# The end of a pipelined group loop in an order of its own, and a weight split moved between engines

## The edit

The last two rounds are replaced by one list, DRAIN, of steps with their group, which every engine follows with the steps it has. In it the scatter of the group before the last stands behind tok of the last group, the router product of that group behind both halves of f2, and hr of that group ahead of n4 of the last. The last group (NG-1) gets its own hrow (in the space of late) and its own idx, and its steps no longer wait for the scatters before. W2 is split in another order (SPLIT): ACT copies five experts after its part of f1, two when the second half of f2 is filled, one after the last h4; VectorE makes all eight differences, two ahead of its f2a, three behind it, one behind the last tok and two behind the plan. GpSimd makes none. The pad rows are stored half by SyncE and half by ACT. The first two loads of w1 are issued as soon as the plan is ready, ahead of the waits for pads, scatters and stores and ahead of the row loads.

```diff
+DRAIN = [("D.h3", NG - 1), ("C.h4", NG - 2), ("C.tok", NG - 2), ("D.f1a", NG - 1), ("D.f1b", NG - 1), ("C.hf", NG - 2),
+         ("D.f1c", NG - 1), ("D.f1d", NG - 1), ("D.f2a", NG - 1), ("D.f2b", NG - 1), ("D.r3", NG - 1), ("C.lg", NG - 2),
+         ("C.hr", NG - 2), ("C.ge", NG - 2), ("D.n4", NG - 1), ("C.rk", NG - 2), ("C.h4", NG - 1), ("C.tok", NG - 1),
+         ("C.scat", NG - 2), ("C.hf", NG - 1), ("C.lg", NG - 1), ("C.ge", NG - 1), ("C.hr", NG - 1), ("C.rk", NG - 1),
+         ("C.scat", NG - 1)]
+SPLIT = [0, 1, 2, 3, 6, 4, 5, 7]
...
+        hrow_last = late[:, 64:64 + TT * TOPK * DX].rearrange("p (n k d) -> p n k d", n=TT, k=TOPK)
...
+        def drain(steps, then={}):
+            for s, i in DRAIN:
+                if s in steps:
+                    steps[s](i)
+                    if (s, i) in then:
+                        then[s, i]()
...
+        def pad_rows(engine, parts):
+            engine.wait_ge(sem("pads_ready"), 1)
+            for e in parts:
+                r = engine.value_load(padi[0:1, e:e + 1], min_val=0, max_val=NE * CAP - P)
+                engine.dma_start(rows_in[bass.ds(r, P), :], zrow).then_inc(sem("padded"), 16)
... SyncE
-                                 .then_inc(sem("w2_loaded"), 16)
+                                 .then_inc(sem(f"w2_loaded{e // 4}"), 16)
-            for e in range(NE):
-                r = sp.value_load(padi[0:1, e:e + 1], min_val=0, max_val=NE * CAP - P)
-                sp.dma_start(rows_in[bass.ds(r, P), :], zrow).then_inc(sem("padded"), 16)
+            pad_rows(sp, range(0, NE // 2))
             sp.wait_ge(sem("plan_ready"), 1)
+            load_tile(0, 0)
+            load_tile(1, 1)
             sp.wait_ge(sem("padded"), 16 * NE)
             sp.wait_ge(sem("scattered"), 16 * NG * TT * TOPK)
             sp.wait_ge(sem("x_stored"), 16 * NG)
             load_rows(0, 0)
             load_rows(1, 1)
-            load_tile(0, 0)
-            load_tile(1, 1)
... every engine
-            rounds(steps, NG + 1, "DC")
-            rounds(steps, NG + 2, "C")
+            drain(steps)
... TensorE
-            pe.wait_ge(sem("w2_parted"), NE - 2)
-            pe.wait_ge(sem("w2_parted_by_pool"), 2)
+            pe.wait_ge(sem("w2_parted"), NE)
... ACT
-            rounds(steps, NG + 2, "C", {"C.h4": high2})
+            def high2_behind_f2():
+                act.wait_ge(*ua.filled(NG + 1, "g1"))
+                high2(SPLIT[5:7])
+            steps["D.f2b"] = lambda i: high2_behind_f2()
+            drain(steps, {("D.f1d", NG - 1): lambda: high2(SPLIT[0:5]), ("C.h4", NG - 1): lambda: high2(SPLIT[7:8])})
+            pad_rows(act, range(NE // 2, NE))
... VectorE
-            rounds(steps, NG + 2, "C", {"C.tok": lambda: low2(0), "C.hf": lambda: low2(1), "C.lg": lambda: low2(2)})
+            steps["D.f1d"] = lambda i: low2(0) or low2(1)
+            drain(steps, {("D.f2a", NG - 1): lambda: low2(2) or low2(3) or low2(4), ("C.tok", NG - 1): lambda: low2(5)})
...
-            for e in range(3, NE - 2):
-                low2(e)
+            for n in range(6, NE):
+                low2(n)
... GpSimd
-            def low2():
-                for e in range(NE - 2, NE):
-                    part_e = slice(e * FC, (e + 1) * FC)
-                    g.wait_ge(sem("w2_high"), e + 1)
-                    g.tensor_tensor(w2low[:, part_e, :], w2all[:, part_e, :], w2high[:, part_e, :].bitcast(F32), ALU.subtract)
-            rounds(steps, NG + 2, "C", {"C.tok": low2})
```

More of the change, by code:

```diff
@@ L277, in build @@
         posk = sb("posk", [P, TOPK, TT, NE])
-        idx = sb("idx", [P, TT, TOPK], U32)
+        idx, idx_last = (sb(n, [P, TT, TOPK], U32) for n in ("idx", "idx_last"))
         cnt = sb("cnt", [P, NE])
@@ L437, in rounds, with hrow_of, idx_of @@
                         then[s]()
+        def drain(steps, then={}):
[4 more added lines that the diff above has]
+                        then[s, i]()
+        def hrow_of(i):
+            return hrow_last if isinstance(i, int) and i == NG - 1 else hrow
+        def idx_of(i):
+            return idx_last if isinstance(i, int) and i == NG - 1 else idx
         def added(k):
@@ L593, in _ @@
             sp.dma_start(b2rows[:, :, :], t["L3_cond_exp_b2"].partition_broadcast(P)).then_inc(sem("b2_loaded"), 16)
-            sp.wait_ge(sem("pads_ready"), 1)
-            for e in range(NE):
-                r = sp.value_load(padi[0:1, e:e + 1], min_val=0, max_val=NE * CAP - P)
-                sp.dma_start(rows_in[bass.ds(r, P), :], zrow).then_inc(sem("padded"), 16)
[L598 to L601, removed]
+            pad_rows(sp, range(0, NE // 2))
             def load_tile(t_, k):
@@ L612, in load_rows @@
                 sp.dma_start(xs[:, k, :], rows_in[bass.ds(r, P), :]).then_inc(sem(f"xs_loaded{k}"), 16)
+            sp.wait_ge(sem("plan_ready"), 1)
+            load_tile(0, 0)
+            load_tile(1, 1)
+            sp.wait_ge(sem("padded"), 16 * NE)
+            sp.wait_ge(sem("scattered"), 16 * NG * TT * TOPK)
+            sp.wait_ge(sem("x_stored"), 16 * NG)
             load_rows(0, 0)
             load_rows(1, 1)
-            load_tile(0, 0)
-            load_tile(1, 1)
             sp.wait_ge(sem("info_kept"), 1)
@@ L1223, in c_hr @@
             def c_hr(i):
-                if not (isinstance(i, int) and i == 0):
+                if not (isinstance(i, int) and i in (0, NG - 1)):
                     act.wait_ge(sem("scattered"), 16 * TT * TOPK * i)
@@ L1228, in c_hr @@
                     for k in range(TOPK):
-                        last = acts(hrow[:, 2 * n:2 * n + 2, k, 0:D], ub.bank(f"hr{n}").rearrange("p (a d) -> p a d", a=2),
+                        last = acts(hrow_of(i)[:, 2 * n:2 * n + 2, k, 0:D], ub.bank(f"hr{n}").rearrange("p (a d) -> p a d", a=2),
                                     ACT.Copy)
@@ L1365, in _, with high2 @@
             rounds(steps, NG, "BDC")
[L1366 to L1371, removed]
+            def high2(experts):
+                for e in experts:
+                    act.wait_ge(sem(f"w2_loaded{e // 4}"), 64)
                     acts(w2high[:, e * FC:(e + 1) * FC, :], w2all[:, e * FC:(e + 1) * FC, :], ACT.Copy)\
                         .then_inc(sem("w2_high"), 1)
-            rounds(steps, NG + 2, "C", {"C.h4": high2})
+            def high2_behind_f2():
[4 more added lines that the diff above has]
+            pad_rows(act, range(NE // 2, NE))
             bank8 = lambda k: (PA if k < 4 else PB)[:, k % 4, :]
@@ L1588, in c_ge @@
                 after(tt(gd[:, :], gp[:, :], ge[:, :], ALU.mult), "gate_step", 4 * i + 3)
-                if not (isinstance(i, int) and i == 0):
+                if not (isinstance(i, int) and i in (0, NG - 1)):
                     wait_apart(v, sem("scattered"), 16 * TT * TOPK * i)
                 for k, a in enumerate((gp, gd)):
-                    cp(hrow[:, :, k, D:D + 1], tok[:, :].unsqueeze(2))
-                    cp(hrow[:, :, k, D + 1:DX], a[:, :].unsqueeze(2))
+                    cp(hrow_of(i)[:, :, k, D:D + 1], tok[:, :].unsqueeze(2))
+                    cp(hrow_of(i)[:, :, k, D + 1:DX], a[:, :].unsqueeze(2))
                 after(ts(tok[:, :], tok[:, :], float(GT), None, ALU.add), "gate_step", 4 * i + 4)
@@ L1608, in c_rk @@
                 after(last, "rank_step", 3 * i + 3)
-                if not (isinstance(i, int) and i == 0):
+                if not (isinstance(i, int) and i in (0, NG - 1)):
                     wait_apart(v, sem("scattered"), 16 * TT * TOPK * i)
-                cp(idx[:, :, :], slot[:, :, :]).then_inc(sem("idx_ready"), 1)
+                cp(idx_of(i)[:, :, :], slot[:, :, :]).then_inc(sem("idx_ready"), 1)
             steps = {"A.ex": a_ex, "A.up": a_up, "A.r1": a_r1, "A.s2": a_s2, "A.n2": a_n2,
@@ L1918, in _, with low2 @@
             rounds(steps, NG, "BDC")
-            rounds(steps, NG + 1, "DC")
-            def low2(e):
+            def low2(n):
+                e = SPLIT[n]
                 part_e = slice(e * FC, (e + 1) * FC)
-                v.wait_ge(sem("w2_high"), e + 1)
+                v.wait_ge(sem("w2_high"), n + 1)
                 tt(w2low[:, part_e, :], w2all[:, part_e, :], w2high[:, part_e, :].bitcast(F32), ALU.subtract)\
                     .then_inc(sem("w2_parted"), 1)
-            rounds(steps, NG + 2, "C", {"C.tok": lambda: low2(0), "C.hf": lambda: low2(1), "C.lg": lambda: low2(2)})
+            steps["D.f1d"] = lambda i: low2(0) or low2(1)
+            drain(steps, {("D.f2a", NG - 1): lambda: low2(2) or low2(3) or low2(4), ("C.tok", NG - 1): lambda: low2(5)})
             v.wait_ge(*ub.read(NG + 1, "rk"))
@@ L2082, in c_scat @@
                     for k in range(TOPK):
-                        g.indirect_dma_start(out=rows_in, out_offset=bass.IndirectOffsetOnAxis(ap=idx[:, n, k:k + 1], axis=0),
-                                             in_=hrow[:, n, k, :], in_offset=None).then_inc(sem("scattered"), 16)
```

(11 more changed lines are left out.)

## The program it belongs to

```python
h = layernorm(x) * ln_g + ln_b
h = (h - h.mean(1)) * rsqrt(h.var(1) + 1e-08)      # over the tokens of a sequence
h = h * gamma[:, None, :] + beta[:, None, :]        # gamma, beta by the sequence's subject
probs = softmax(h @ router_w)
gates, idx = top_k(probs, 2);  gates = gates / gates.sum(-1)
hid  = relu(einsum('nd,edf->nef', h, exp_w1) + exp_b1)       # 8 experts, 256 -> 1024
eout = einsum('nef,efd->ned', hid, exp_w2) + exp_b2          # 1024 -> 256
out  = x + einsum('ned,ne->nd', eout, combine)               # combine: gates at idx
```

## Where the time went without the edit

| What | before |
|---|---|
| time, median of 3 runs | 1514.42 us (1514.39 to 1519.97) |
| the profiled execution: its time / its span | 1514.43 us / 1512.6 us |
| busy: PE, DVE, ACT, POOL | 1244.1, 853.0, 626.3, 551.4 us |
| PE busy from 900 to 950 us | 36.3 us |
| PE busy from 950 to 1010 us | 8.67 us |
| granted TensorE clock from 950 to 1010 us | 0.50 |
| first product of the expert loop | 1014.25 us |

### One profiled run, no edit

One profiled execution on the slowest core, in us unless ns is written; L12 is line 12 of the kernel. 1 busy time (PEld: TensorE's weight loads), 2 busy tenths in 40 slices (PEclk: granted clock), 3 DMA queues, 4 the chain that ended last, 5 costly groups with the idle time before them and its releaser, 6 DMA issues.

```text
span 1512.6 us, 33342 instructions
## 1 busy us (share of the span) xinstructions
PE 1244.1 (82%) x9974; PEld 1047.6 (69%) x9975; DVE 853.0 (56%) x2148; ACT 626.3 (41%) x1338; POOL 551.4 (36%) x638
## 2 busy tenths in 40 slices
PE   3698783476989998989898888139999999999993
PEld 3687783254666665657575655129999999999993
DVE  6677773344558576675848462655454454454451
ACT  3355541143646473727373633513333333333331
POOL 4577781222314251524243412622233233233231
PEclk9899996588999999999899998559999999999997
DMA  7311114011303030302121015146666666666664
GB/s 175 90 43 48 40 46 101 4 44 27 71 1 85 19 95 9 92 12 83 28 70 42 29 63 203 70 123 203 207 196 187 206 196 187 206 199 185 206 199 131
DMA packets 152217, 159.57 MB, mean 105 GB/s; under 512 B 81248, under 2 KB 130904, under 8 KB 151960
## 3 DMA queue, kind: packets, MB, share of 16 engines
q1 hardware_dynamic: 133160, 133.09, 28.9%
q0 software_dynamic: 13616, 17.78, 5.7%
q10 hardware_dynamic: 5376, 7.87, 1.8%
HBM read 130.97 MB, written 31.92 MB: 108 GB/s over the span
## 4 chain that ended last, share of the span: by engine, by line
PE 62%; DVE 11%; POOL 4%; issue 4%; ACT 3%; DMA 1%; SPq 1%; POOLq 0%; DVEq 0%; ACTq 0%
PE banks_b L1075 13%; PE banks_a L644 11%; PE banks_a L1062 9%; PE banks_b L1062 8%; PE banks_a L820 5%; PE banks_a L727 3%; PE banks_b L644 2%; PE banks_b L765 2%; PE banks_b L836 2%; PE banks_b L752 1%; DVE more L1559 1%; ACT early L1110 1%; POOL rows_in L2083 1%; PE banks_a L1050 1%; PE banks_b L744 1%
## 5 line engine op out<-in xcount | busy, mean ns | idle before, releaser
L1075 PE MATMUL banks_b<-w2high,hid_h 128*128 x568 | 166.5, 293 | 0.0
L1075 PE MATMUL banks_b<-w2high,hid_l 128*128 x568 | 160.5, 283 | 0.0
L1075 PE MATMUL banks_b<-w2low,hid_h 128*128 x568 | 160.4, 282 | 0.0
L1110 ACT ACTIVATE hid<-banks_a,b1c 128x128 f32<-128x128 f32 x288 | 82.4, 369 | 183.7 <-PE banks_a L1062 183.7
L1110 ACT ACTIVATE hid<-banks_b,b1c 128x128 f32<-128x128 f32 x280 | 80.1, 368 | 150.2 <-PE banks_b L1062 150.2
L1062 PE MATMUL banks_a<-xsT,w1slot 128*128 128x128 f32 x1152 | 136.0, 277 | 3.3 <-DMA w1slot<-L_cond_exp_w 3.3
L2182 POOL DMA_INDIRECT sums<-ys,idxc x71 | 117.1, 1649 | 56.0 <-POOL idxc L2179 51.3
L1062 PEld LDWEIGHTS banks_a<-xsT,w1slot 128*128 128x128 f32 x1152 | 133.3, 194 | 3.6 <-issue 3.6
L1062 PE MATMUL banks_b<-xsT,w1slot 128*128 128x128 f32 x1120 | 130.8, 275 | 0.0
L1062 PEld LDWEIGHTS banks_b<-xsT,w1slot 128*128 128x128 f32 x1120 | 128.2, 192 | 0.0
L820 PE MATMUL banks_a<-late,wff 128*128 128x512 f32 x256 | 123.9, 641 | 1.5 <-ACT early L1110 1.5
(11 more groups left out here) (378 smaller groups left out, 2991.0 us busy)
## 6 DMA issues: line engine op xcount, KB each, us to landing
w1slot<-L_cond_exp_w SPq DMA_DIRECT2D x71, 1024.0 KB, 4.9
early<-fside_Bx16xSxS SPq DMA_DIRECT2D x64, 256.0 KB, 4.0
xs<-rows_in SPq DMA_DIRECT2D x71, 129.0 KB, 4.5
w2raw<-L_cond_exp_w SPq DMA_DIRECT2D x8, 1024.0 KB, 12.3
r_ins<-x SPq DMA_DIRECT2D x72, 64.0 KB, 2.1
early<-x1n SPq DMA_DIRECT2D x8, 512.0 KB, 3.9
sums<-xres SPq DMA_DIRECT2D x8, 512.0 KB, 4.4
x1n<-xmT ACTq DMA_DIRECT2D x36, 64.0 KB, 2.0
```

The lines of the kernel that those rows point to most:

```text
L1075: last = mm(bank8(6 + k)[:, 0:D], h[:, k, f, :], w[:, bass.ds(e * FC + f, 1), :].rearrange("p a n -> p (a n)"), start=(f + n == 0), stop=( ...
L1110: return nc.scalar.activation(out, src, func, **kw)
```

## Timing with the edit

Faster: a run takes 0.89% less time than it did.

The changed kernel takes 1501.53 us (median of 4 runs, 1501.2 to 1501.64) where the kernel before took 1514.91 us beside it; the ratio is 0.9911, 95% interval 0.9896 to 0.9926, so it is 13.4 us faster. The profiled execution has a span of 1499.2 us (1512.6 us before). Busy times hardly move: PE 1244.4, DVE 848.1, ACT 625.9, POOL 544.6 us. The granted TensorE clock from 950 to 1000 us is 0.54, and the expert loop starts at 1001.59 us instead of 1014.25 us (both from the chain of waits; the timeline after has its first product 0.2 us earlier, beside the last turn of rows).

What follows compares the result with a forecast made beforehand. From 900 to 1014 us the last token group's dependent chain was taken to bound the kernel. Savings of 8.1, 8.8 and 3.7 us sum to 20.6 us, plus perhaps 1 to 2 us from TensorE: 1493 us, range 1487 to 1500 us.

Steps and rivals of the forecast that it cites:

- a chain of queueing: From 900 to 1014 us: dependent steps of the last token group bound the kernel, two pieces of them only queueing.
- the sum: Total over the last group's chain: 8.1 us at the power, 8.8 us at the product, 3.7 us at w1, 20.6 us.
- gives the last group buffers of its own: Part of the change freeing the last group's chain from queueing; no cost was set against it.
- the early w1 load: Before the first expert tile: w1 lands at 1014.1 us, rows are ready at 1010.4 us; loading earlier saves 3.7 us.
- VectorE's scale product: After the last group's power: 8.94 us beside GpSimd's two W2 subtractions; taking these off GpSimd saves 8.8 us.
- GpSimd's power: After the last group's variance: it waits behind eight scatters of the group before; putting them behind it saves 8.1 us.
- The subtraction that moved: One 2.29 us W2 subtraction leaves the chain before ranking, one enters after the variance, contending with the power; these cancel.
- TensorE's new order: Transposes of h4 in a gap, router product behind f2: may give 1 to 2 us, partly lost before the last normalisation.
- The copies of W2: ACT's two copies of 1.82 us, ahead of the last normalisation, lose part of TensorE's 1 to 2 us.
- The next limit: At the end of the last group's chain: GpSimd's sixteen scatters in a row limit next, near the same moment.
- The way to a slower kernel: If W2 halves land late, eight copies and six subtractions, 28.3 us, stand in the chain; the time is 1522 us.

## Review

### Why the prediction was wrong

The direction was right: a chain of queueing, and not TensorE or traffic, bounded the end of the group loop. The size was not: 21.4 us were forecast (1514.42 to 1493 us) and 13.4 us measured, and 1501.53 us lies above the range of 1487 to 1500 us. The step that failed is the sum, which charged nothing for the last group's own buffers ("gives the last group buffers of its own"), where they cost about 5 us, and counted the early w1 load at its full 3.7 us, where it brought nothing. Together, 8.8 us, these two terms cover the 8.0 us that are missing. The miss of the range is narrow: run again on another chip, the changed kernel took 1499.09 us where the kernel before took 1514.57 us, nearly the same ratio (0.9907 against 0.9911).

- **The main cause of the gain** is the chain of the last group, 17.7 us shorter from the first load of W2, which is issued ahead of all that was reordered, to the first product of the expert loop. In it, VectorE's scale product, which had waited out two W2 subtractions on GpSimd, fell from 8.93 us to 0.17 us, 8.8 us as forecast. With these two subtractions put back on GpSimd alone the product and the step behind it took 8.9 us again and the kernel 1506.42 us, 0.32% more by the ratios to the kernel before. The second part is GpSimd's power (which turns the variance into a reciprocal standard deviation), no longer queued behind eight scatters: from the variance to the end of the power 5.0 us instead of 11.1 us. These 6.1 us are the 8.1 us forecast, less the 1.9 us by which the power itself grew beside a W2 subtraction; that growth was forecast apart (below). With the scatters alone put back ahead of the power, the first product came 4.5 us later in the trace, and the time was 1504.36 us, with an interval (ratio 0.9914 to 0.9959) that does not by itself tell it from the changed kernel.
- **The lost 5.07 us** lie ahead of all that was reordered. The new 32-byte index buffer moves every buffer behind it by 32 bytes, by the layout from byte 40704 (a multiple of 256) to 40736 for the one that takes the attention bias. The 256 KB bias loads, in pieces of 256 bytes, went from a median of 3.9 us to 5.4 us, and the first W2 load from 899.45 to 904.52 us. Most of the delay arises at the eight bias loads of the first group, and there the chain of waits runs through them: from the first of them to the second load of x1n behind them 18.2 us instead of 14.8 us. With the index buffer cut from a free space instead, the loads took 4.0 us, the W2 load came at 899.43 us and the kernel took 1495.15 us, inside the range forecast. With the 32 bytes added to the kernel before, and nothing else, it was 3.9 us slower (ratio 1.0026, 1.0016 to 1.0035), which is the surer price, as single traces differ by some us ahead of the W2 load. A page of the Trainium skill bears on this, DMA: Bandwidth & Descriptors, section How a descriptor splits into AXI transactions: a descriptor's transactions start at multiples of 256 bytes, so one that starts off such a multiple begins with a transaction from the multiple below it. By that rule a 256-byte piece needs two transactions where it needed one; the page speaks of what a transaction reads, and the bias loads write into the shifted buffer. The trace agrees for the pieces of 256 bytes (3.9 to 5.4 us) and for the stores out of a shifted buffer in pieces of 1 KB (4.4 to 5.9 us), but not for loads into one in pieces of 1 KB (3.9 to 4.0 us).
- **The early w1 loads** were forecast to bring 3.7 us and brought nothing. The first product stopped waiting for w1, but the two 1 MB loads ran beside the last scatters: the loads themselves took a median of 10.7 us instead of 5.9 us to land, and the last scatter landed after 6.85 us instead of 3.56 us. With the loads put back behind the rows it landed after 2.44 us, and the kernel took 1499.66 us beside 1499.09 us for the changed one on the same chip.
- **The subtraction that moved**, one of W2 that leaves the chain ahead of the ranking while another enters it beside the power, did cancel, as forecast: 2.2 us left the ranking, and the power, run beside a subtraction of 2.28 us, took 4.88 instead of 2.94 us.
- **TensorE's new order** was forecast at 1 to 2 us, partly lost. f2, the second product of the feed-forward block, was read to its end 2.2 us earlier, but ACT began the last normalisation only 2.7 us after its inputs were ready (951.55 to 954.23 us), because the row copies (2.07 us), a table load (1.28 us) and the gate exponential stand ahead of it now. The variance came 0.6 us earlier in all. The copies of W2, which the prediction named as well, did not hold it up: they ended at 949.82 us, and ACT then waited 0.92 us for TensorE.
- **The next limit**, GpSimd's sixteen scatters in a row, was forecast near the same moment, and there it is: GpSimd ended the first eight at 977.46 us and sat idle for 1.53 us until the last group's indices came (0.30 us stand between any two scatters). By these numbers, an estimate, a chain made shorter between the power and the indices by more than about 1.2 us would have gained no more.
- **The way to a slower kernel**, 28.3 us of W2 splitting on the chain, did not come: seven of ACT's copies ended by 949.82 us beside or right behind f2, and the products for f2 were read within 0.5 us of being ready. Those 0.5 us, in which VectorE ended a subtraction, are all that the splitting added ahead of the last normalisation.

### What to carry to other kernels

A new buffer is not free even when no one waits for it: where buffers are laid out one behind the other, look at the start addresses of all that follow, and compare a stretch that the change does not touch; if that moved, find out why first. When two in-order engines share work, price a step not by its length but by what the other engine runs beside it. And a load that is issued earlier to leave the chain should be checked against the transfers that are still on the chain.

### What the runs showed of the hardware

Transfers of the same packets and bytes took 21.1% instead of 14.5% of the DMA engines' time once the buffers lay 32 bytes further, by the layout off a multiple of 256. Only this one shift was tried, so the runs do not tell which multiple is needed, and not why the 1 KB loads are spared.

A VectorE and a GpSimd instruction that both read SBUF, the on-chip memory, waited for each other's end here: a 0.17 us VectorE product took 4.46 us beside a 4.47 us GpSimd subtraction (8.94 us for two), and GpSimd's power took 4.88 instead of 2.94 us beside a VectorE subtraction of 2.28 us. The Trainium skill's page SBUF — State Buffer says so in the section Who interferes with whom: a VectorE instruction with two SBUF inputs contends with a GpSimd instruction that reads SBUF. The trace agrees in both directions. The same page infers that such an instruction does not hold up the descriptors that GpSimd makes for a transfer. Here the measurement differs, and it decides: the scatters took 2.11 and 1.90 us beside VectorE's subtractions, 2.91 us in another kernel, and 0.96 to 1.16 us where none ran. Whether the descriptors wait or the reading of the indices, the runs do not tell.
